# Second graph attention: one ratio per target, evictions two units later, values summed by halving

**Trace summary.** How to read it: one execution, slowest core, us unless ns; L and a number is a source line. 1 busy time by engine, 2 the same in 40 slices (tenths; PEclk the granted TensorE clock), 3 DMA queues, 4 the chain that set the end, 5 groups by cost and what they waited for, 6 DMA issues and landing times. The chain is left out here.

```text
span 4478.7 us, 151198 instructions
## 1 busy us (share of the span) xinstructions
PE 3800.9 (85%) x64084; PEld 3042.8 (68%) x64084; DVE 3934.2 (88%) x4261; ACT 2778.0 (62%) x3290; POOL 2344.2 (52%) x1014
## 2 busy tenths in 40 slices
PE   8889788888888888888888876667599889898986
PEld 4555566666666666666666655556499889898986
DVE  5666799999999999999999988999589889888986
ACT  3333466666666666666666652222498888888885
POOL 1111598999999999999999994444000000000000
PEclk9999899999999999999999997888799999999998
DMA  6776322121221221211212204444311221222111
GB/s 215 227 230 218 83 56 47 43 57 32 57 57 33 57 49 41 56 41 48 57 32 57 56 11 145 138 144 133 130 53 42 85 85 59 71 77 85 59 68 59
DMA packets 296722, 368.77 MB, mean 82 GB/s; under 512 B 89952, under 2 KB 257248, under 8 KB 290016
## 3 DMA queue, kind: packets, MB, share of 16 engines
q1 hardware_dynamic: 296160, 359.78, 27.0%
HBM read 222.63 MB, written 137.10 MB: 80 GB/s over the span
## 5 line engine op out<-in xcount | busy, mean ns | idle before, releaser
L645 ACT ACTIVATE attend_probs<-attend_probs,const_exp_bias 128x1024 f32<-128x1024 f32 x1024 | 1178.1, 1151 | 631.3 <-DVE attend_probs L678 626.2
L678 DVE SCALAR_TENSOR_TENSOR attend_probs<-attend_s_ps,layer_clip_mask 128x1024 f32<-128x1024 f32 x1024 | 1207.7, 1206 | 101.0 <-PE attend_s_ps L594 100.4
L1410 PE MATMUL attend_acc<-attend_product,attend_positive 128*128 128x65 bf16 x8192 | 1079.9, 195 | 97.0 <-DVE attend_negative L1495 78.7
L1410 PE MATMUL attend_acc<-attend_low,attend_positive 128*128 128x65 f16 x8192 | 1079.2, 195 | 32.9 <-issue 32.9
L1410 PE MATMUL attend_acc<-attend_product,attend_negative 128*128 128x65 bf16 x8192 | 1080.2, 195 | 5.0 <-issue 5.0
L1410 PE MATMUL attend_acc<-attend_low,attend_negative 128*128 128x65 f16 x8192 | 1080.5, 195 | 1.6 <-issue 1.5
L1442 ACT ACTIVATE attend_sign<-attend_src_row,attend_factors 128x2048 int8<-128x2048 f32 x512 | 989.3, 1990 | 131.2 <-DVE attend_positive L1490 116.1
L594 PE MATMUL attend_s_ps<-attend_q_high,attend_k_split 128*128 128x512 f16 x2048 | 801.2, 391 | 274.3 <-DVE attend_probs L678 206.7
L688 DVE TENSOR_TENSOR attend_rest<-attend_probs 128x1024 f16<-128x1024 f32 x512 | 946.3, 1848 | 0.0
L1410 PEld LDWEIGHTS attend_acc<-attend_product,attend_positive 128*128 128x128 fp8e4 x8192 | 803.9, 98 | 105.4 <-issue 103.5
L1410 PEld LDWEIGHTS attend_acc<-attend_low,attend_positive 128*128 128x128 fp8e4 x8192 | 799.1, 98 | 34.7 <-issue 34.7
(11 more groups left out here) (121 smaller groups left out, 7125.7 us busy)
## 6 DMA issues: line engine op xcount, KB each, us to landing
attend_src_row<-src_rows SPq DMA_DIRECT2D x32, 1024.0 KB, 4.9
v_split<-project_v_out SPq DMA_DIRECT2D x32, 520.0 KB, 3.0
v_whole<-project_v_sum SPq DMA_DIRECT2D x32, 520.0 KB, 4.7
attend_values<-v_split SPq DMA_DIRECT2D x32, 520.0 KB, 6.9
attend_whole<-v_whole SPq DMA_DIRECT2D x32, 520.0 KB, 8.5
v_ones<-finish_v SPq DMA_DIRECT2D x16, 1040.0 KB, 7.3
attend_values<-v_ones SPq DMA_DIRECT2D x32, 520.0 KB, 3.4
project_x_in<-in_x SPq DMA_DIRECT2D x32, 512.0 KB, 5.8
```

What stands on the lines that cost most here:

```text
L645: nc.scalar.activation(probs[u % P_RING][:], probs[u % P_RING][:], ACT.Exp, bias=c.exp_bias[:], scale=SCALE).then_inc(probs_ready, 1)
L678: nc.vector.scalar_tensor_tensor(out=probs[u % P_RING][:], in0=s_ps[u % S_RING][:], scalar=-RAW_CLIP, in1=c.clip_mask[:, KT * j:KT * (j + ...
L1410: mm = nc.tensor.matmul(to[:, side * DV:(side + 1) * DV], matrices[side][:, j2, cols], part[:, side, j, :], start=first, stop=False, skip_ ...
```

**Starting point.**

| what | value |
|---|---|
| time, median of 3 | 4479.65 us |
| profiled execution: its own time / span of the trace | 4480.75 us / 4478.7 us |
| granted TensorE clock, mean over the span | 0.944 |
| busy shares of the span: PE, DVE, ACT | 85%, 88%, 62% |
| 3880 to 4040 us (second attention): PE, DVE, ACT busy | 144.85, 142.75, 138.49 of 160 us |
| masks L1490 and L1495, each | 256 times, 1218 ns |
| multiply L1507, take_low L1512, per instruction | 1233 ns, 2313 ns |
| residual L1570 and L1576, two of each a batch | 2284 and 2285 ns |
| statistics L1584, 16 a batch | 412 ns |
| second attention: longest waits of DVE, at the eviction L1540 for PE | 104.8 us in 126 waits |
| of PE, for the negative matrix / for "issue" | 78.7 us / 56.6 us |

**Reference program.**

```python
q = (h @ W).reshape(B, N, H, D)                     # H = 4 heads, D = 64
e = e_src[:, :, None, :] + e_dst[:, None, :, :]
e = jnp.where(e >= 0, e, 0.2 * e)
e = jnp.where((adj > 0)[None, :, :, None], e, -9e15)
attn = jax.nn.softmax(e, axis=2)
h_prime = jnp.einsum('bijh,bjhd->bihd', attn, q)
x = _layernorm(x + jax.nn.elu(h_prime.reshape(B, N, H * D)))
```

**Patch.** The result of a head was the positive sum times one target factor plus the negative sum times another; now it is the positive sum plus the negative sum times one ratio, since the normalization removes a common factor. `prepare_layer1` computes that ratio alone. Each bank is evicted by two instructions, a product of its negative half and an add of its positive half, in place of one product of both halves and one add over the head. The eviction moves from behind unit 0 of the next head to behind its unit 2, and the rest of the head's and batch's side work moves with it. The sum of the values is made by adding halves, four levels, in place of one reduction, and reaches only the positive half of a bank (65 columns in place of 130). ScalarE's exponentials come two units later.

```diff
 ONE_IN_F8 = 56.0
-FACTORS = 5
+FACTORS = 4
 MINUS_DST = 2
-TARGET = 3
+RATIO = 3
 DMA = 16
...
             for k, source, scale, bias in ((0, d[:], 1.0, c.source_bias[:]), (1, d[:], SLOPE, c.source_bias[:]),
-                                           (TARGET, exponents[:, 0], 1.0, 0.0),
-                                           (TARGET + 1, exponents[:, 1], 1.0, 0.0)):
+                                           (RATIO, above[:], SLOPE - 1.0, 0.0)):
                 nc.scalar.activation(factors[:, :, :, k, :].rearrange("p b h t -> p (b h) t"),
...
             dve.wait_ge(dve_step, 1)
-            nc.vector.tensor_scalar(small[:], total[:], SLOPE, None, ALU.mult).then_inc(dve_step, 1)
-            dve.wait_ge(dve_step, 2)
-            nc.vector.tensor_tensor(largest[:], total[:], small[:], ALU.max).then_inc(dve_step, 1)
-            dve.wait_ge(dve_step, 3)
-            nc.vector.tensor_tensor(exponents[:, 0], total[:], largest[:], ALU.subtract)
-            nc.vector.tensor_tensor(exponents[:, 1], small[:], largest[:], ALU.subtract).then_inc(exponents_ready, 1)
+            nc.vector.tensor_scalar(above[:], total[:], 0.0, None, ALU.max).then_inc(exponents_ready, 1)
             dve.wait_ge(degree_ready, 1)
...
     S_RING, G_RING = 4, 4
+    EVICT_AT = G_RING - 2
     BANK_T = 3
     BANKS = -(-NT // BANK_T)
     PSUM_BANKS = 8
     WORDS = N // 4
-    PREP_STEPS = 5
+    LEVELS = NT.bit_length() - 1
+    PREP_STEPS = 4 + LEVELS
     assert BODY_UNITS % S_RING == 0 and BODY_UNITS % G_RING == 0 and H * BANKS % PSUM_BANKS == 0 and B > 2
...
         low = [sb(f"low{i}", [P, 2, NT, DV], F16) for i in range(2)]
-        total = sb("total", [P, DV], F32)
-        total_high = [sb(f"total_high{i}", [P, 2, DV], BF16) for i in range(2)]
-        total_low = [sb(f"total_low{i}", [P, 2, DV], F16) for i in range(2)]
+        total = sb("total", [P, TH, DV], F32)
+        total_high = [sb(f"total_high{i}", [P, DV], BF16) for i in range(2)]
+        total_low = [sb(f"total_low{i}", [P, DV], F16) for i in range(2)]
         sign = [sb(f"sign{i}", [P, PAIR, N], I8) for i in range(S_RING)]
         positive = [sb(f"positive{i}", [P, PAIR, N], I8) for i in range(G_RING)]
         negative = [sb(f"negative{i}", [P, PAIR, N], I8) for i in range(G_RING)]
-        scaled = [sb(f"scaled{i}", [P, NT, 2, DV], F32) for i in range(2)]
+        sums = [sb(f"sums{i}", [P, NT, DV], F32) for i in range(2)]
         inverse = sb("inverse", [P, NT], F32)
...
                         ends = t == NT - 1 or t % BANK_T == BANK_T - 1
-                        for part, sums in enumerate((total_high, total_low)):
-                            mm = nc.tensor.matmul(to, c.no_edge[:, cols].bitcast(F8), sums[i][:].rearrange("p s d -> p (s d)"),
+                        for part, totals in enumerate((total_high, total_low)):
+                            mm = nc.tensor.matmul(to[:, 0:DV], c.no_edge[:, cols].bitcast(F8), totals[i][:],
                                                   start=False, stop=part == 1 and ends, skip_group_check=True)
...
 
-        EXP_AFTER = (UNITS - 2, UNITS - 1)
+        EXP_AFTER = (UNITS, UNITS + 2)
 
...
 
-            def add_values(b, h):
-                i = h % 2
-                nc.vector.tensor_reduce(total[:], values[i][:].rearrange("p t d -> p d t"), AXIS_FREE, ALU.add
-                                        ).then_inc(prep_step, 1)
+            def add_values(b, h, level):
+                width = TH >> level
+                if level == 0:
+                    pairs = values[h % 2][:, 0:width, :], values[h % 2][:, width:2 * width, :]
+                else:
+                    dve.wait_ge(prep_step, PREP_STEPS * (H * b + h) + 3 + level)
+                    pairs = total[:, 0:width, :], total[:, width:2 * width, :]
+                nc.vector.tensor_tensor(total[:, 0:width, :], *pairs, ALU.add).then_inc(prep_step, 1)
 
             def split_total(b, h, part):
                 head = H * b + h
                 i = h % 2
-                both = total[:].unsqueeze(1).to_broadcast([P, 2, DV])
-                dve.wait_ge(prep_step, PREP_STEPS * head + 4 + part)
+                dve.wait_ge(prep_step, PREP_STEPS * head + 3 + LEVELS + part)
                 if part == 0:
-                    nc.vector.tensor_copy(total_high[i][:], both).then_inc(prep_step, 1)
+                    nc.vector.tensor_copy(total_high[i][:], total[:, 0, :]).then_inc(prep_step, 1)
                 else:
-                    nc.vector.tensor_tensor(total_low[i][:], both, total_high[i][:], ALU.subtract
+                    nc.vector.tensor_tensor(total_low[i][:], total[:, 0, :], total_high[i][:], ALU.subtract
                                             ).then_inc(split_ready, 1)
 
-            def evict(b, h, k):
+            def scale_bank(b, h, k):
                 head = H * b + h
...
                 count = tiles.stop - tiles.start
-                factor = factors[h][:, TARGET:TARGET + 2, tiles].rearrange("p s t -> p t s")
-                nc.vector.tensor_tensor(scaled[i][:, tiles], acc[(BANKS * h + k) % PSUM_BANKS][:, 0:count],
-                                        factor.unsqueeze(3).to_broadcast([P, count, 2, DV]), ALU.mult
-                                        ).then_inc(banks_evicted, 1)
-
-            def add_sums(b, h):
+                factor = factors[h][:, RATIO, tiles].unsqueeze(2).to_broadcast([P, count, DV])
+                nc.vector.tensor_tensor(sums[i][:, tiles], acc[(BANKS * h + k) % PSUM_BANKS][:, 0:count, 1], factor,
+                                        ALU.mult).then_inc(negatives_scaled, 1)
+
+            def add_bank(b, h, k):
                 i = h % 2
-                dve.wait_ge(banks_evicted, PSUM_BANKS + BANKS * (H * b + h + 1))
-                nc.vector.tensor_tensor(scaled[i][:, :, 0], scaled[i][:, :, 0], scaled[i][:, :, 1], ALU.add
-                                        ).then_inc(group_added, 1)
+                dve.wait_ge(negatives_scaled, BANKS * (H * b + h) + k + 1)
+                tiles = bank_tiles(k)
+                nc.vector.tensor_tensor(sums[i][:, tiles],
+                                        acc[(BANKS * h + k) % PSUM_BANKS][:, 0:tiles.stop - tiles.start, 0],
+                                        sums[i][:, tiles], ALU.add).then_inc(banks_evicted, 1)
 
             def invert(b, h):
                 head = H * b + h
-                dve.wait_ge(group_added, head + 1)
+                dve.wait_ge(banks_evicted, PSUM_BANKS + BANKS * (head + 1))
                 if not (isinstance(head, int) and head == 0):
                     dve.wait_ge(group_ready, head)
-                nc.vector.reciprocal(inverse[:], scaled[h % 2][:, :, 0, DH]).then_inc(inverse_ready, 1)
+                nc.vector.reciprocal(inverse[:], sums[h % 2][:, :, DH]).then_inc(inverse_ready, 1)
 
             def divide(b, h):
                 if h == 0 and not (isinstance(b, int) and b == 0):
                     dve.wait_ge(mid_ready, 2 * b)
                 dve.wait_ge(inverse_ready, H * b + h + 1)
-                nc.vector.tensor_tensor(hidden[:, :, h * DH:(h + 1) * DH], scaled[h % 2][:, :, 0, 0:DH],
+                nc.vector.tensor_tensor(hidden[:, :, h * DH:(h + 1) * DH], sums[h % 2][:, :, 0:DH],
                                         inverse[:].unsqueeze(2).to_broadcast([P, NT, DH]), ALU.mult
...
 
-                if q == 0:
+                if q == EVICT_AT:
                     for k in range(BANKS):
-                        evict(b, h, k)
-                elif q == 1:
-                    add_sums(b, h)
+                        scale_bank(b, h, k)
+                        if k > 0:
+                            add_bank(b, h, k - 1)
+                    add_bank(b, h, BANKS - 1)
+                elif q == EVICT_AT + 1:
                     invert(b, h)
-                elif q == 2:
+                elif q == EVICT_AT + 2:
                     divide(b, h)
 
             def prepare_head(b, h, q):
 
-                if q == 2:
-                    multiply(b, h, 0)
-                elif q == 3:
-                    multiply(b, h, 1)
-                elif q == 4:
+                if q in (1, 2):
+                    multiply(b, h, q - 1)
+                elif q == EVICT_AT + 2:
                     take_low(b, h)
-                elif q == 5:
-                    add_values(b, h)
-                elif q >= 6:
-                    split_total(b, h, q - 6)
+                elif q == UNITS - 2:
+                    add_values(b, h, 0)
+                    add_values(b, h, 1)
+                elif q == UNITS - 1:
+                    for level in range(2, LEVELS):
+                        add_values(b, h, level)
+                    for part in range(2):
+                        split_total(b, h, part)
 
             def finish_batch(b, h, q):
 
-                if h == 0 and q == UNITS - 2:
-                    add_x1(b, 0)
-                elif h == 0 and q == UNITS - 1:
-                    add_positive(b, 0)
```

(29 more changed lines are left out.)

**Outcome.** Run time went up by 1.4%.

| kernel | time (median) | ratio to the kernel before, 95% interval |
|---|---|---|
| changed | 4540.94 us | 1.0137 [1.0120, 1.0155] |
| before, same chip | 4478.3 us | |

The change makes the kernel 62.6 us slower, where about 40 us less had been forecast. The profiled execution took 4542.66 us.

A forecast was written before the change was run, and what follows sets the result against it. TensorE and VectorE, both nearly full, bound the second attention. Per-head savings, less the new stall, loop edge and slow clock, take a batch from 154.3 to 149 us; eight batches save about 40 us: 4,438 us, range 4,395 to 4,474.

The forecast's parts named there:

- what the arithmetic is worth: Second attention, per head: VectorE saves 1.2 us net from adds, reduction and evictions; TensorE about 0.9 us from halved no-edge matmuls.
- The twelve half evictions: VectorE, per head: six evictions of 0.56 us become twelve of about 0.35 us.
- the four adds: VectorE, per head: put at 1.6 us, against the 2.05 us for most of the reduction that they replace.
- the new stop at the third bank: TensorE at the next head: two of eight banks free, so it stops at its third, a new stall of 1.6 us.
- Two masks and three half evictions: VectorE's work before TensorE can go on: about 3.1 us after the old head's end, against 1.5 us of work.
- 1.2 us for moments alone: TensorE's time for a head: 34.3 us, but 35.5 where moments come before the eviction.
- the head that gets the residual: Head where residual and statistics gather: 41.5 us of VectorE.
- the one before it: Head without the gathered residual: about 34.3 us of TensorE.
- a stop at the edge of TensorE's loop and slow-clock stretches: Per batch in the second attention: 3 us at the loop's edge and slow-clock stretches, within a batch of 149 us.
- VectorE's wait at the eviction: VectorE waits 3.22 us for the first bank, 0.5 us for each further one; evicting two units later removes these waits.
- The prediction's own case for a slower kernel: Late eviction stalls TensorE every head until the clock falls, 3 to 4 us a head more: about 4,515 us; slower, chance 0.10.

**Why the prediction was wrong.**

**The main cause: order, not work.** The changed kernel took 4540.94 us against 4478.3. With its new arithmetic in the old order it took 4442.53 us; with the changed order but the evictions back behind the next head's first unit 4488.19 us; with all of it 4540.94 us. So the arithmetic saves 36 us, the late evictions cost 53 us, and the rest of the moved side work (residual and statistics, division, products) 46 us. The 98 us of order eat the gain and make the 63 us. In the traces the loss is time in which TensorE stands: 199 us of the second attention in place of 136, with 111.5 us of it in 24 new stops, in three heads of each batch, at the third bank of the next head.

**Right: what the arithmetic is worth.** The prediction counted savings of 1.2 us a head of VectorE and 0.9 us of TensorE. The twelve half evictions took 351 ns each (about 350 forecast), the four adds 1,636 ns (1.6 us forecast), and with the old order a batch of four heads went from 154.3 to 150.1 us.

**Right in kind, wrong in size: the new stop at the third bank.** The prediction named it: the next head finds two of eight banks free, and TensorE must wait until VectorE has evicted a third. It sized the usual stop at 1.6 us; the 24 stops took 4.6 us on average, 2.76, 5.08 and 7.02 us in three heads of one batch. (The fourth head begins at the edge of TensorE's loop over batches, with a stop of 3.82 us that isn't at the third bank and that the kernel before has too, with 3.68 us.) The step that failed is what stands between the old head's end and the first bank given back. "Two masks and three half evictions" left out the product for the next head: it is placed before those masks, and it waits for the same event, the old head's last matmul, since it overwrites the product buffer which that head reads (42 us of such waits in all, where it had none). With the products moved behind the eviction the stops were 1.68, 3.93 and 5.86 us in three heads, 1.1 us less each, and the kernel took 4519.88 us, 21 us less. The rest is the batch's side work in the same stretch. In the first batch, which has no such work, the three stops are 2.7 to 2.9 us; in a later one a residual piece of 2.29 us stands in the stretch of the 5.08 us stop, and statistics (1.40 us) and moments (1.16 us) in that of the 7.02 us stop, where the prediction had added 1.2 us for moments alone.

**Wrong: residual and eviction in each other's way.** The prediction gave 41.5 us to the head that gets the residual and 34.3 to the one before it. The intervals between evictions were 40.0, 41.7, 43.7 and 37.8 us, all above their forecasts. The base was too low as well: heads of the first batch took 37.9 and 38.4 us, with a stop of 2.7 to 2.9 us each, against 34.3. With early evictions and the residual still gathered, two residual pieces, a division and the low parts stood behind one unit, 8 us without a mask, and TensorE stopped for 4.6 us; with the residual back over two heads, and the late eviction kept, the kernel took 4526.02 us, 15 us less than the changed one.

**Under-counted: the clock.** The prediction counted a stop at the edge of TensorE's loop and slow-clock stretches, 3.4 us a batch together. In the changed kernel the two longest stops at the third bank are each followed by 3 to 6 us at the granted clock of 0.50, where a window of 2 us holds about 41 matmuls in place of 71, and so are six of the nine shortest (2.7 to 2.9 us). Adding up the missing matmuls after one 5.08 us stop gives 84, or 2.4 us. From 3400 to 4360 us the mean granted clock went from 0.98 to 0.93, and TensorE's busy time stayed the same (3803.0 against 3800.9 us) although it had less to stream; with the new arithmetic in the old order, at 0.97, it was 3780.7 us.

**The gain that wasn't one.** VectorE's wait at the eviction went from 105 to 14 us, nearly all of it, as forecast. But its waits for TensorE ahead of the positive mask grew from 40 to 165 us, and 42 us appeared before the products. VectorE can run only as far ahead as the ring of four matrices lets it, so that a wait taken out of one place came back in the next, while TensorE, which had stood for 94 of the 960 us from 3400 to 4360, now stood for 138.

**The alternative that came true, in part.** The prediction's own case for a slower kernel, a stop with a falling clock at every head, priced 4,515 us and got one chance in ten. The measured time is 26 us above even that. The alternative held only the late eviction; with the evictions back behind the first unit the rest of the moved work still cost 46 us, and no alternative stood for that. The trace before had shown a low clock behind a stop: 0.57 over the 4 us from 3676 us, behind this one of 3.68 us at the loop's edge:

```profile
3675.12 0.19 PE L1410 MATMUL attend_acc<-attend_product,attend_positive 128*128 128x65 bf16 x1 [3.68 <-DVE attend_negative L1495]
```

**What stays open.** On the kernel before, evictions two units later cost 30 us; between the two kernels with the new arithmetic and the old residual they go with 83 us (4442.53 to 4526.02), the products' place included. The products' place accounts for about 21 of the difference; the rest, and how the 46 us divide between residual, division and products, weren't separated. What ends the stop at the loop's edge stays open too.

**What to carry to other kernels.**

When an eviction is put later so that it doesn't wait, count the banks that the next group finds free, and list everything that the evicting engine has to do between the last matmul and the first bank given back, other pieces that wait for the same matmul among them. Side work between the pieces that feed a consumer is best spread: 8 us of it behind one unit emptied the consumer's queue. A saving in work and a change of order are two changes; measured apart, here, one was worth -36 us and the other +98.

**What the runs showed of the hardware that was not expected.**

The length of a stop alone doesn't tell whether the clock falls. The changed kernel has nine stops of 2.7 to 2.9 us at the third bank: after six of them (3825 us, for one) the granted clock was 0.50, after three (3662 us, for one) it stayed at 1.00. A stop of 2.29 us at 3681 us was followed by 0.50, one of 3.54 us at 4352 us by 1.00. Every stop of 3.8 us and more was followed by 0.50, for 3 to 6 us.

At the edge of TensorE's loop over batches it stopped for 3.4 to 4.0 us in every kernel of this study, with early evictions or late ones, though in the changed kernel the masks of the first two units were made and the first two banks were free. Moving the products away shortened the other stops by 1.1 us and left this one (3.82 and 3.86 us).
